# An eight-layer kernel: the quantised attention's per-step work divided among the engines, and the last feed-forward's schedule, changed together

**Profiler page.** How to read it: one execution, slowest core, us unless ns; L and a number is a source line. 1 busy time by engine, 2 the same in 40 slices (tenths; PEclk the granted TensorE clock), 3 DMA queues, 4 the chain that set the end, 5 groups by cost and what they waited for, 6 DMA issues and landing times.

```text
span 1733.1 us, 26920 instructions
## 1 busy us (share of the span) xinstructions
PE 1374.4 (79%) x9109; PEld 962.1 (56%) x9122; DVE 1217.3 (70%) x2705; ACT 958.6 (55%) x2865; POOL 277.4 (16%) x347
## 2 busy tenths in 40 slices
PE   4775665388898897996799995788888899977886
PEld 3653444156675665675567762444444457765664
DVE  4786887679889999874454418888888885644432
ACT  2552677387687786881456513667766772323121
POOL 0000322143353443442000000000000000000000
PEclk8995787699899999997999998556555558978888
DMA  5302000100000000004200000000000001000000
GB/s 196 144 4 97 1 0 1 52 1 7 1 1 6 1 3 3 1 1 159 98 1 1 1 1 19 1 2 1 0 0 0 1 1 49 0 1 0 1 0 24
DMA packets 13581, 38.09 MB, mean 22 GB/s; under 512 B 2201, under 2 KB 8866, under 8 KB 10802
## 3 DMA queue, kind: packets, MB, share of 16 engines
q1 hardware_dynamic: 13490, 36.99, 5.7%
HBM read 35.94 MB, written 1.05 MB: 21 GB/s over the span
## 4 chain that ended last, share of the span: by engine, by line
PE 47%; DVE 35%; ACT 8%; issue 7%; POOL 2%; DVEq 0%; DMA 0%; ACTq 0%; POOLq 0%; another core or an unknown queue 0%
PE PS L2287 4%; PE PS L2267 4%; PE PS L2899 4%; DVE small L2407 3%; DVE work L1134 2%; DVE work L2417 2%; PE PS L1874 2%; PE PS L1803 2%; PE PS L690 2%; PE PS L1367 2%; PE PS L1905 2%; DVE work L1161 2%; PE PS L2934 2%; PE PS L1375 2%; DVE small L1183 1%
## 5 line engine op out<-in xcount | busy, mean ns | idle before, releaser
L2407 DVE TENSOR_REDUCE small<-PS 128x1 f32<-128x1024 f32 x128 | 156.3, 1221 | 18.1 <-PE PS L2267 12.9
L2352 ACT ACTIVATE work<-PS,small 128x1024 f32<-128x1024 f32 x128 | 154.8, 1209 | 23.9 <-DVE small L2409 23.0
L212 POOL TENSOR_TENSOR rstd<-moments,eps 128x1 f32<-128x1 f32 x56 | 13.5, 240 | 923.2 <-DVE moments L192 923.2
L2287 PE MATMUL PS<-ident_b,work 128*128 128x128 bf16 x1024 | 122.6, 295 | 41.9 <-DVE work L2417 35.5
L1250 POOL TENSOR_TENSOR small<-small,minus_half 128x4 f32<-128x4 f32 x96 | 108.9, 1135 | 263.1 <-ACT small L1290 262.8
L1375 PE MATMUL PS<-late 128*128 128x512 f16 x384 | 103.6, 402 | 58.5 <-DVE work L1177 34.7
L2267 PE MATMUL PS<-early,work 64*128 64x512 bf16 x256 | 121.9, 575 | 4.6 <-ACT work L2352 2.8
L2287 PEld LDWEIGHTS PS<-ident_b,work 128*128 128x128 bf16 x1024 | 92.3, 133 | 47.2 <-DVE work L2417 36.9
L1340 ACT ACTIVATE work<-PS,small 128x128 f32<-128x128 f32 x256 | 90.3, 364 | 48.0 <-DVE small L1184 48.0
L2345 ACT COPY work<-PS 128x512 f32<-128x512 f32 x128 | 75.0, 586 | 68.6 <-PE PS L2287 68.6
L1375 PEld LDWEIGHTS PS<-late 128*128 128x128 f16 x384 | 36.1, 101 | 112.0 <-DVE work L1177 46.7
(11 more groups left out here) (407 smaller groups left out, 3436.4 us busy)
## 6 DMA issues: line engine op xcount, KB each, us to landing
late<-in_C_proj SPq DMA_DIRECT2D x1, 4096.0 KB, 12.4
ctxT<-in_ctxT SPq DMA_DIRECT2D x24, 128.0 KB, 2.6
late<-in_C_q SPq DMA_DIRECT2D x1, 2048.0 KB, 9.1
late<-in_C_qx SPq DMA_DIRECT2D x1, 2048.0 KB, 12.6
late<-in_F_w SPq DMA_DIRECT2D x2, 1024.0 KB
late<-in_B_gate SPq DMA_DIRECT2D x1, 1024.0 KB, 8.4
late<-in_B_up SPq DMA_DIRECT2D x1, 1024.0 KB, 10.2
late<-in_B_down SPq DMA_DIRECT2D x1, 1024.0 KB, 12.0
```

Source lines behind the costliest of these rows:

```text
L2287: last = nc.tensor.transpose(bank(g, 1).bitcast(BF16)[:, b * P:(b + 1) * P], E_[g]["pb"][:, b * P:(b + 1) * P], ident_b[:])
L2352: nc.scalar.activation(E_[g]["e"], banks(g, 2), ACT.Exp, scale=small[:, g, h:h + 1], bias=small[:, g, 48 + h:49 + h], accum_out=small[:, g ...
L2407: ch.link(nc.vector.tensor_reduce(small[:, g, 80:81], banks(g, 2), AX.X, ALU.max))
```

**Starting point.**

| what | value |
|---|---|
| median of 3 runs | 1738.55 us (1736.21 to 1738.9) |
| the profiled execution | 1734.91 us, span 1733.1 us |
| busy over the span | PE 1374.4 us, DVE 1217.3 us, ACT 958.6 us, POOL 277.4 us |
| quantised attention: first and last row maximum start at | 1085.1 us and 1420.8 us |
| last feed-forward: first norm to the end of the last down projection | 1572.0 to 1726.1 us |

**Reference program.**

```python
def _L2_xattn_ref(x, cond, Wq, bq, Wkv, bkv, Wp, bp):          # 16 heads of 16
    q = x @ Wq + bq; k, v = split(cond @ Wkv + bkv)
    q = fq_sym(q * 0.25, axis=-1)    # s = max|q|/127, at least 1e-8; clip(round(q/s)) * s
    k = fq_sym(k, axis=-1)
    v = fq_sym(v, axis=2)            # one scale for a column, over all 1024 keys
    attn = softmax(q @ k.T)
    attn = fq_unsigned(attn, axis=-1)   # round(attn/s) * s, s = max/255
    return (attn @ v) @ Wp + bp

def _L3_ffn_ref(input, ...):
    x = fwht(x * SU_ug) / 64                      # 256 wide
    x_up   = x @ W_up.T   * (Wscale_ug[:1024] * 64)
    x_gate = x @ W_gate.T * (Wscale_ug[1024:] * 64)
    x = silu(x_gate) * x_up
    x = fwht(x * SU_dp) / 64                      # 1024 wide
    return x @ W_down.T * (Wscale_dp * 64)

x = x + tanh(g_xattn[2]) * _L2_xattn_ref(_layernorm(x), ctx_2048, ...)
x = x + tanh(g_ffn[3]) * _L3_ffn_ref(_layernorm(x), ...)
```

**Patch.** In the attention: the query's factor 0.25 goes into the scales that are read anyway (the floor becomes 4e-8); GpSimd multiplies the queries by their reciprocal steps; VectorE writes the rounded queries once and ScalarE copies them to the two other parts; GpSimd multiplies the output by the reciprocal of the softmax sum; the values' column scale is applied by ScalarE as it copies the turned output, from a column made once by a TensorE transpose; the projection's bias times its gate is added to `X` by GpSimd right after the norm has read it, so that VectorE adds the projection to `X` straight from PSUM. These pieces lie in slots of their own. Step 0's queries are still quantised on VectorE ahead of the loop.

In the last feed-forward: the slot of step `s` now holds gate and up of all four chunks of `s`, then the turning and rotation of `s + 1` around the down projection of `s - 1`, then the hidden rotation of `s`. VectorE takes the statistics of `s + 1` at the slot's start, and its norm between the products of chunks 0 and 1; the butterflies of `s` follow its last product. The four slots are written out rather than looped. In the last slot hidden rotation and down projection alternate by chunks.

```diff
-        E_outread = flag("E_outread")
+        E_qsteps = follow(B_h)
+        E_qscaled = follow(B_hturned)
+        E_qwhole = follow(B_hT)
+        for f in (E_qsteps, E_qscaled, E_qwhole):
+            f.base -= G
+        E_less_vsum = follow(B_hhad)
+        E_biased = follow(B_hq)
+        E_vs_col = root[:, 0, 40:42]
...
-        def step_of(ch, x, s, r):
+        def step_of(ch, x, s, least):
 
             ch.link(nc.vector.tensor_reduce(s, heads16(x), AX.X, ALU.max, apply_absolute_value=True))
-            ch.link(nc.vector.tensor_scalar(s, s, 1.0 / 127, 1e-8, ALU.mult, ALU.max))
-            ch.link(nc.vector.reciprocal(r, s))
...
+            ch.mark(nc.vector.tensor_scalar(E_bias[:, 3 * D:4 * D], E_bias[:, 3 * D:4 * D], gates[:, 0, 2:3], None, ALU.mult))
...
+        def E_add_bias(pool, i):
+            for g in range(G):
+                pool.wait_ge(xn_ready.sem, xn_ready.at(i, g))
+                rows_of = X[:, i * G + g, :]
+                nc.gpsimd.tensor_tensor(rows_of, rows_of, E_bias[:, 3 * D:4 * D], ALU.add).then_inc(E_biased.sem, 1)
+
         def E_before_gpsimd(pool, ch):
             norm_gpsimd(pool, ch, 0)
+            E_add_bias(pool, 0)
...
-                    pe.wait_ge(E_outread.sem, E_outread.at(i, g))
+                    pe.wait_ge(x_done.sem, x_done.at(i, g))
...
+                    for k in range(KC):
+                        nc.tensor.transpose(bank(1, 0)[:, k * P:(k + 1) * P], E_vs[:, 0, k * P:(k + 1) * P], ident[:])
...
-                    pe.wait_ge(E_o.sem, E_o.at(i, g))
+                    pe.wait_ge(E_less_vsum.sem, E_less_vsum.at(i, g))
...
+                if n in (E_Q + 7, E_Q + 10) and not last_step(i):
+                    b = (n - E_Q - 1) // 3 - 2
+                    whole = E_[b]["stack"]
+                    act.wait_ge(E_qwhole.sem, E_qwhole.at(i + 1, b))
+                    nc.scalar.copy(whole[:, :, 1:3, :], whole[:, :, 0, :].unsqueeze(2).broadcast_to([P, HE, 2, DE])).then_inc(E_qstack.sem, 1)
                 if what == E_OT:
                     act.wait_ge(E_oturned.sem, E_oturned.at(i, g))
-                    nc.scalar.copy(E_[g]["oT"].rearrange("p a b -> p (a b)"), bank(g, 1)[:, 0:D]).then_inc(E_oTs.sem, 1)
+                    for k in range(KC):
+                        last = nc.scalar.activation(E_[g]["oT"][:, k, :], bank(g, 1)[:, k * P:(k + 1) * P], ACT.Copy, scale=E_vs_col[:, k:k + 1])
+                    last.then_inc(E_oTs.sem, 1)
...
-                if n == E_DEPTH and not last_step(i):
+                if n in (E_UNITS + 2, E_UNITS + 3):
+                    b = n - E_UNITS - 2
+                    t = heads16(E_[b]["t"])
+                    pool.wait_ge(E_less_vsum.sem, E_less_vsum.at(i, b))
+                    nc.gpsimd.tensor_tensor(t, t, over_d(small[:, b, 16:32]), ALU.mult).then_inc(E_o.sem, 1)
+                if last_step(i):
+                    return
+                if n == E_DEPTH:
                     norm_gpsimd(pool, ch, i + 1)
+                if n == E_DEPTH + 2:
+                    E_add_bias(pool, i + 1)
+                if n in (E_Q + 3, E_Q + 6):
+                    b = (n - E_Q) // 3 - 1
+                    pool.wait_ge(E_qsteps.sem, E_qsteps.at(i + 1, b))
+                    nc.gpsimd.tensor_tensor(heads16(E_[b]["u"]), heads16(E_[b]["t"]), over_d(small[:, b, 16:32]), ALU.mult).then_inc(E_qscaled.sem, 1)
...
+        def E_q_steps(dve, ch, i, g):
+
+            dve.wait_ge(E_qread.sem, E_qread.at(i, g))
+            s, r = small[:, g, 96:112], small[:, g, 16:32]
+            step_of(ch, E_[g]["t"], s, 4e-8)
+            return nc.vector.reciprocal(r, s)
+
+        def E_q_whole(e, part):
+            return nc.vector.tensor_scalar(e["stack"][:, :, part, :], heads16(e["u"]), MAGIC, MAGIC, ALU.add, ALU.subtract)
+
         def E_quantised_q(dve, ch, i, g):
 
             e = E_[g]
-            dve.wait_ge(E_qread.sem, E_qread.at(i, g))
-            ch.link(nc.vector.tensor_scalar(e["t"], e["t"], DE ** -0.5, None, ALU.mult))
-            s, r = small[:, g, 96:112], small[:, g, 16:32]
-            step_of(ch, e["t"], s, r)
-            ch.link(nc.vector.tensor_tensor(heads16(e["u"]), heads16(e["t"]), over_d(r), ALU.mult))
+            ch.link(E_q_steps(dve, ch, i, g))
+            ch.link(nc.vector.tensor_tensor(heads16(e["u"]), heads16(e["t"]), over_d(small[:, g, 16:32]), ALU.mult))
             for part in range(3):
-                last = nc.vector.tensor_scalar(e["stack"][:, :, part, :], heads16(e["u"]), MAGIC, MAGIC, ALU.add, ALU.subtract)
+                last = E_q_whole(e, part)
             last.then_inc(E_qstack.sem, 1)
 
         def E_switch(ch, i, g):
 
-            ch.mark(nc.vector.tensor_copy(small[:, g, 0:16], small[:, g, 96:112]))
-            ch.link(nc.vector.tensor_scalar(small[:, g, 32:48], small[:, g, 96:112], -1.0, None, ALU.mult))
+            ch.mark(nc.vector.tensor_scalar(small[:, g, 0:16], small[:, g, 96:112], DE ** -0.5, None, ALU.mult))
+            ch.link(nc.vector.tensor_scalar(small[:, g, 32:48], small[:, g, 96:112], -DE ** -0.5, None, ALU.mult))
...
-                    nc.vector.tensor_tensor(E_[g]["u"], bank(g, 1)[:, 0:D], E_bias[:, 3 * D:4 * D], ALU.add).then_inc(E_outread.sem, 1)
-                    dve.wait_ge(E_outread.sem, E_outread.at(i, g))
-                    add_to_x(dve, ch, i * G + g, E_[g]["u"], gates[:, 0, 2:3])
+                    dve.wait_ge(E_biased.sem, E_biased.at(i, g))
+                    add_to_x(dve, ch, i * G + g, bank(g, 1)[:, 0:D], gates[:, 0, 2:3])
...
+                    ch.mark(nc.vector.tensor_copy(E_vs_col, bank(1, 0)[:, 0:D].rearrange("p (k t) -> p k t", k=KC)[:, :, 0]))
...
-                    ch.link(nc.vector.tensor_tensor(e["t"], bank(b, 0)[:, 0:D], E_vsum, ALU.subtract))
-                    ch.link(nc.vector.tensor_tensor(heads16(e["t"]), heads16(e["t"]), over_d(small[:, b, 16:32]), ALU.mult))
-                    nc.vector.tensor_tensor(e["t"], e["t"], E_vs[:, 0, :], ALU.mult).then_inc(E_o.sem, 1)
+                    nc.vector.tensor_tensor(e["t"], bank(b, 0)[:, 0:D], E_vsum, ALU.subtract).then_inc(E_less_vsum.sem, 1)
                 if last_step(i):
                     return
                 if n == E_DEPTH:
@@ -2447,7 +2489,11 @@
                 if n == E_DEPTH + 2:
                     E_normed_x(dve, i + 1)
                 if n in (E_Q + 3, E_Q + 6):
-                    E_quantised_q(dve, ch, i + 1, (n - E_Q) // 3 - 1)
+                    E_q_steps(dve, ch, i + 1, (n - E_Q) // 3 - 1).then_inc(E_qsteps.sem, 1)
+                if n in (E_Q + 5, E_Q + 8):
+                    b = (n - E_Q) // 3 - 1
+                    dve.wait_ge(E_qscaled.sem, E_qscaled.at(i + 1, b))
+                    E_q_whole(E_[b], 0).then_inc(E_qwhole.sem, 1)
...
+        def H_steps(ch, first, slot, last):
+
+            first()
+            for s in range(STEPS):
+                slot(s)
+                if ch:
+                    ch.restart()
+            last(STEPS - 1)
...
+            def slot(s):
+                if s + 1 < STEPS:
+                    norm_stats(ch, s + 1)
+                product(s, 0)
+                if s + 1 < STEPS:
+                    normed(s + 1)
+                product(s, 1)
+                product(s, 2)
+                product(s, 3)
+                butterflies(s)
+                if s:
+                    add(s - 1)
+
+            H_steps(ch, first, slot, add)
...
+            def slot(s):
+                for c in range(CHUNKS):
+                    silu(s, c)
+                if s + 1 < STEPS:
+                    x_T(s + 1)
+                    rotated_T(s + 1)
+                for c in range(CHUNKS):
+                    y_T(s, c)
...
+            def down(s, c):
+                pe.wait_ge(H_yTs.sem, H_yTs.at(s, c))
+                if c == 0:
+                    pe.wait_ge(x_done.sem, x_done.nth(s, -1))
+                for f in (2 * c, 2 * c + 1):
+                    for g in range(G):
+                        last = nc.tensor.matmul(PS[:, H_DOWN, g * D:(g + 1) * D], H_yT[:, f, g * P:(g + 1) * P], wH["down"][:, f, :],
+                                                start=f == 0 and g == 0, stop=f == FC - 1 and g == G - 1)
+                if c == CHUNKS - 1:
...
+            def slot(s):
+                for c in range(CHUNKS):
+                    gate_and_up(s, c)
+                if s + 1 < STEPS:
+                    turn_x(s + 1)
+                if s:
+                    for c in range(CHUNKS):
+                        down(s - 1, c)
+                if s + 1 < STEPS:
+                    rotate(s + 1)
+                    for c in range(CHUNKS):
+                        rotate_hidden(s, c)
+                else:
+                    rotate_hidden(s, 0)
+                    rotate_hidden(s, 1)
+                    for c in range(CHUNKS):
+                        down(s, c)
+                        if c + 2 < CHUNKS:
+                            rotate_hidden(s, c + 2)
```

(222 more changed lines are left out.)

**Predicted.** TensorE was taken to bound the last feed-forward, and VectorE, with TensorE just behind, the attention. From 1738.5 us, 25 us (last feed-forward) and 12 us (attention) were subtracted, giving 1701.5 us; predicted 1701 us, between 1689 and 1715.

**After the run.** Faster: a run takes 3.0% less time than it did.

The kernel takes 1685.38 us (median of 4 runs, 1684.08 to 1686.88) where the kernel before takes 1737.38 us: 52.0 us less, a ratio of 0.9704 with a 95% interval of 0.9687 to 0.972. The forecast was 1701 us and its range ended at 1689 us. The profiled execution took 1686.88 us with a span of 1685.1 us, 48.0 us shorter than the span before.

A forecast was written before the change was run, and what follows sets the result against it.

The forecast's parts named there:

- 25 us to the last feed-forward: Last feed-forward: three steps save about 8.5 us each, first slot's loss and last slot's gain about 3 us each; 25 us taken.
- 12 us to the attention: Attention: work removed from VectorE was counted as 3 us saved a step, 12 us over four.
- The last feed-forward is bound by TensorE, which stands still for the next step's norm: Last feed-forward: TensorE bounds the time but idles once a step, busy for 31.5 of 37.5 us.
- A step's matmuls need 28.9 us at full clock, so three steps save 8.5 us each: Last feed-forward: 31.5 - 2.6 = 28.9 us of matmuls a step; with norm and rotation ready early, three steps save about 8.5 us each.
- The first slot loses 3 us and the last wins 3: Last feed-forward: first slot lacks a down projection to hide butterflies, about 3 us lost; last interleaves rotation and down, about 3 won.
- VectorE bounds the attention, and 5 us a step leave it: Attention: VectorE is busy 69.9 of 80 us; removed roundings, products, factor and bias add come to 5 us a step.
- only 3 us a step come through: Attention: TensorE just behind, two more ScalarE copies and GpSimd handoffs reduce the saving from 5 to 3 us a step.
- the strongest way to a slower kernel: Attention stalls some 5 us a step, last feed-forward's clock stays half; kernel ends near 1745 us; slower given 0.03.

**Why the forecast had the direction and the mechanisms but too small a gain.**

The forecast put 25 us to the last feed-forward and 12 us to the attention, 37 us in all, and 52.0 us were measured. By the two profiles the last feed-forward gave 5.9 us more than that and the attention 2.7; the unchanged layers between gave 3.5 that were not forecast, and the attention started 1.1 us later. Together with the 37 that is 48.0 us, and the other 4.0 are the distance of the two profiled executions from their medians. The main cause of the measured outcome is that TensorE no longer stands still once a step in the last feed-forward: with the last feed-forward's new order alone the kernel took 1701.88 us beside 1736.14, two thirds of the gain; with the attention's division of work alone it took 1720.52 us. The two ratios, 0.9789 and 0.9911, multiply to 0.9702 where both together measured 0.9704.

- **The last feed-forward is bound by TensorE, which stands still for the next step's norm: right.** A middle slot fell from 37.43 to 26.41 us, and over it TensorE is busy throughout (26.40 of 26.40 us, at a clock of 1.00). With nothing changed in the new kernel but the norm, moved behind the butterflies so that TensorE waits 8.6 us a slot, it took 1713.39 us: 28.0 of the 52.0 us were lost.
- **A step's matmuls need 28.9 us at full clock, so three steps save 8.5 us each: this is the step that failed.** They need 26.4 us. From the old slot's 31.5 us of matmuls only 2.6 were taken, the excess of the first half of gate and up (9.55 against 6.91 us). But the rotation just ahead of it, 3.80 us in the same chain of waits, ran at half clock from end to end (granted clock 0.50), where it takes 1.73 us in the new kernel. With five matmuls of 512 columns, whose results nobody reads, put into the idle time of the kernel before, it was 9.0 us faster and the slot 4.2 us shorter: the rotation fell to 2.01 us and gate and up to 7.17, both at a clock of 1.00. So of the 5.1 us between 31.5 and 26.4 the half clock made 4.2. The other 1.0 is matmuls that start behind a short wait, at full clock: 0.3 us each in the rotation and in gate and up, and 0.4 in the transposes, which take 0.44 us a pair in the kernel before and 0.44 us for all four in the new one, at a clock of 1.00 in both. The stretch that the forecast read had a hint: a mean clock of 0.86 over its 37.5 us is, as an estimate, 10.5 us at half clock, and an excess of 2.6 us in gate and up fills only 5.3 of them. Over the stretch 10.2 of the 30.9 us saved are matmuls that ran faster, and 20.7 us are time without one.
- **The first slot loses 3 us and the last wins 3: mis-sized, and the last step is the larger miss.** From its first gate and up to the next the first step takes 29.53 us instead of 23.89, 5.6 us lost. It also has the hidden rotation now, which runs partly at half clock after the wait for the butterflies (5.47 us at a clock of 0.69, against 3.53 at 1.00), and its gate and up takes 15.84 us instead of 14.10; with the attention left as before that is 14.10 in the new order too, and the step loses 3.8 us. From the last step's gate and up to the end of its down projection it takes 32.8 us instead of 49.2, 16.4 us won where the forecast had 8.5 and 3: the slot no longer carries the hidden rotation and down projection of the step before it (10.4 us), the first half of its gate and up no longer takes 9.60 us (2.7), the interleaved rotation and down projection save 2.5, and 0.8 is a shorter wait. The two middle steps win 8.7 and 11.0 us where 8.5 were forecast for each. The sum is 30.4 us, where 25 were forecast.
- **VectorE bounds the attention, and 5 us a step leave it: right; but that only 3 us a step come through: too small.** VectorE's busy time there fell by 17.8 us (six tiles quantised in the loop at 1.29 us, and eight outputs and projections at 1.27 us, make 17.9 by the trace: not the 20 of four full steps), and the stretch by 14.7 us, 83% of it, where 12 of 20 were forecast. The discount was made because TensorE, 68 of 80 us busy, looked just as full. With VectorE's time given back as operations that nobody reads, and all handoffs left as in the new kernel, the stretch grew by 22.3 us as VectorE's busy time grew by 21.9 us. In the kernel before, the new one and this one the rest, stretch less VectorE's busy time, is 44.9, 48.0 and 48.4 us: nearly a constant. By that account the handoffs to GpSimd and the additional ScalarE work (copies of 621 ns, and two of some 370 ns for the turned output) cost the 3.1 us between the first two; they were not taken away by themselves.
- **What the forecast named as the strongest way to a slower kernel**, stalls on ScalarE and GpSimd in the attention and a half clock kept through the new slots, did not come about: the attention is 14.7 us shorter, and the clock of the middle slots is 1.00.
- **Not forecast at all:** the two untouched layers between took 134.9 us instead of 138.4, nearly all of it in their matmuls (119.7 us busy instead of 123.1 for the same 496), at a clock of 0.84 against 0.83. With the attention's part alone and with the norm moved back behind the butterflies they take 134.9 us as well, and with the last feed-forward's part alone 138.4. But the new attention's code is not what does it: with VectorE's time given back they took 138.3 us, and with the matmuls that nobody reads, where the attention is that of before, 135.9. So it is a matter of when the half clock meets them; which moment does it wasn't tried, and it stays open. In the kernel with the attention's part alone the last feed-forward, unchanged, took 4.2 us more, so such shifts of a few us go either way.

The Trainium skill, in "TensorE: Matmul & The Clock Gate", section "What's actually happening", says that the array's clock is halved by default and that activity releases it. The runs agree: a matmul of 128x256 of gate and up takes 379 ns in the new kernel's middle slots, at a clock of 1.00, and up to 794 ns in the kernel before, and with the idle time filled with matmuls the clock of the rotation behind it was 1.00 instead of 0.50.

**What to carry to other kernels.**

When a gap on TensorE closes, count its length and then what the matmuls behind it lose to the half clock; look at every group of matmuls after the gap, each against the same instruction elsewhere in the trace, not only at the one that stands out. A cheap test, before a schedule is rewritten, is to fill the gap with matmuls that nobody reads: what a slot gains by it is the clock's share. Where an engine is the fullest of several that look alike, as VectorE was here (303 of 348 us busy beside TensorE's 298), time taken from it can come through nearly in full, here 14.7 of 17.8 us; giving the time back as operations without a reader shows in one run whether it does.

**What the runs showed of the hardware that was not expected.**

- A VectorE product of two SBUF operands (128x256 f32) takes 414 ns alone and 799 ns beside a GpSimd product of 621 ns: it started 0.10 us after GpSimd's and ended 0.28 us after it. Where VectorE's product started first, it was GpSimd's that grew, from 0.62 to 0.73 us. In the new kernel that costs little, as the operations beside GpSimd's products are row maxima from PSUM (1.16 to 1.22 us, no longer than elsewhere). The Trainium skill states it in "SBUF — State Buffer", section "🔬 SBUF: two separate sides": the port pair that VectorE and GpSimd share is locked for a whole instruction, also against a VectorE operation with two SBUF inputs. The trace agrees in that the later of two such operations takes longer (799 against 414 ns). That it stands for the whole of the other is not shown: VectorE's product ended 0.28 us behind GpSimd's, less than the 414 ns it takes alone.
- The work moved to GpSimd was dearer there but hidden: a product of 424 ns on VectorE takes 621 ns on GpSimd, the bias add 725 ns, and its busy time in the attention rose from 4.4 to 17.4 us of 333.6.
- The price of the half clock was not larger behind a longer idle time. In the new kernel with the norm moved behind the butterflies, 8.6 us without a matmul were followed by 2.6 us lost in the matmuls of the slot. In the kernel before, 3.9 us without a matmul, with three more waits of 0.4, 0.9 and 0.7 us among the transposes and the rotation behind them, were followed by 4.2 us lost to the clock. In the new kernel's last step 8.2 us passed without a matmul (1660.15 to 1668.36), the clock behind them was 1.00, and rotation and down projection took 10.7 us where 10.4 is their time at full clock. What decides between these no run isolates.
